# One kernel of a decoder layer: scores in two float32r parts, and work moved from the ends to beside the attention

## What was changed

- Scores: q and k are split into two parts with 12 low bits cleared in the high one (`HIGH`), staged as float32r. One head takes 64 partitions, so that two heads (`h % 2`) stand in the two halves; `ks` and `qs` hold four part products of eight channels and two rows for the maxima. The masks come in by products over 64 rows. Maxima use a ring of three banks, and units of at most 256 keys hold two heads.
- Front stage: written out per batch in the order `FRONT`; x1 and the first tap move to ScalarE, the third part goes, SP stages group 0 behind the stores of batch 0, and ScalarE clears the slots.
- Attention: VectorE's division goes (ScalarE keeps the undivided halves in `v_all`, GpSimd divides a batch at a time); projection, normalisation, router and scatter of batches 0 to 2 stand beside later groups (`BESIDE`), with GpSimd and ScalarE taking a part.
- Experts: 35 tiles instead of 36, 16 slots instead of 4; the first six (`FIRST`) are planned from batches 0 to 2 and run beside batch 3's scatter. The scattered rows hold the normalised token, x1 + x2 and the number, so each tile adds its residual, normalises (by a root from integer start and three steps) and is scattered into the output itself; the last stage goes.
- `keep_turning` puts in spare products ahead of the last batch's steps, and all loops are unrolled.

```diff
-TILES = NB * KT + NE
+TILES = NB * KT + NE - 1
+SLOTS = 16
+FIRST = 6
 REGION = NB * T + P
...
-            k = 4 if n == 128 else 2 if n == 256 else 1
-            out += [(t, 512 * chunk, n, tuple(range(h, h + k)), chunk) for h in range(0, 4, k)]
+            heads = ((0, 2), (1, 3)) if n <= 256 else ((0,), (1,), (2,), (3,))
+            out += [(t, 512 * chunk, n, h, chunk) for h in heads]
     return out
...
+def place(n, heads, h):
+
+    return h % 2, (h - heads[0]) // 2 * n
+
+
+def rows(h, k):
+
+    return slice(64 * (h % 2), 64 * (h % 2) + k)
...
-            qs.append(rb(f"qs{g}", [P, 4, T], BF16))
-            ks.append(rb(f"ks{g}", [P, 4, T], BF16))
+            qs.append(rb(f"qs{g}", [P, 2, T], F32R))
+            ks.append(rb(f"ks{g}", [P, 2, T], F32R))
...
+        FRONT = [("x", 0, 0), ("setup", 0, 1), ("x", 1, 2), ("b", 0, 3), ("b", 1, 0),
+                 ("u0", 0, 1), ("u1", 0, 2), ("u0", 1, 3), ("u1", 1, 0), ("y", 0, 1), ("y", 1, 2),
+                 ("x", 2, 3), ("b", 2, 0), ("h", 0, 3), ("x", 3, 1), ("u0", 2, 0), ("b", 3, 1),
+                 ("u1", 2, 2), ("u0", 3, 0), ("h", 1, 1), ("u1", 3, 3), ("y", 2, 2), ("y", 3, 1),
+                 ("q", 0, 0), ("qr", 0, 3), ("k", 0, 0), ("h", 2, 2), ("kr", 0, 3), ("v", 0, 1),
+                 ("q", 1, 0), ("qr", 1, 2), ("k", 1, 3), ("h", 3, 1), ("kr", 1, 0), ("v", 1, 2),
+                 ("q", 2, 1), ("qr", 2, 3), ("k", 2, 0), ("kr", 2, 2), ("v", 2, 1), ("q", 3, 3),
...
+        TURNS = NEU // 2
+        AT_MAX, AT_OUT0, AT_OUT1 = 1, 2, 7
+        PLACES = []
+        for n in range(4 * NB):
+            for i in range(TURNS):
+                PLACES += [(n, 4 * i + c) for c in range(4)]
+                if i == AT_MAX and n > 0:
+                    PLACES.append((n, MAXIMA))
+                if i == AT_OUT0 and n > 1:
+                    PLACES.append((n, OUT_0))
+                if i == AT_OUT1 and n > 1:
+                    PLACES.append((n, OUT_1))
+        PLACE = {p: i for i, p in enumerate(PLACES)}
+
+        def ring_bank(n, what):
+            return 5 + PLACE[n, what] % 3
+
+        TURN_O, PROJECT, TURN_N, LOGITS, RANKS = "turn o", "project", "turn normal", "logits", "ranks"
+        BESIDE = {}
+        for b in range(NB - 1):
+            first = 4 * b + 6
+            BESIDE[first, 1] = TURN_O, b
+            BESIDE[first, 4] = PROJECT, b
+            BESIDE[first + 2, 0] = TURN_N, b
+            BESIDE[first + 2, 2] = LOGITS, b
+            BESIDE[first + 2, 8] = RANKS, b
...
+        def stage(eng, b, g, first=False):
+
+            q_g = q_parts[b].rearrange("g r j d s t -> g r (j d) (s t)")
+            k_g = k_parts[b].rearrange("g r j d s t -> g r j d (s t)")
+            for r in range(2):
+                for c in range(2):
+                    at = 64 * r + 2 * HD * c
+                    eng.dma_start(qs[g][at:at + 2 * HD, :, :].rearrange("p s t -> p (s t)").bitcast(F32),
+                                  q_g[g, r]).then_inc(s_stage[g], 16)
+                    for m in range(2):
+                        eng.dma_start(ks[g][at + HD * m:at + HD * m + HD, :, :].rearrange("p s t -> p (s t)").bitcast(F32),
+                                      k_g[g, r, c]).then_inc(s_stage[g], 16)
+                if not first:
+                    eng.dma_start(qs[g][64 * r + KR:64 * r + KM, :, :].bitcast(F32),
+                                  zero2[:, :].unsqueeze(1).broadcast_to([2, 2, T])).then_inc(s_stage[g], 16)
...
+            for m in range(NB):
+                if m == 1:
+                    for u in range(2):
+                        sp.wait_ge(s_stored[u][0], 32)
+                    sp.wait_ge(s_clear, 1)
+                    stage(sp, 0, 0, first=True)
+                for k, dram in ((0, q_parts), (1, k_parts)):
+                    dst = dram[m].rearrange("g r j d s t -> j (g r) (d s) t")
+                    sp.wait_ge(s_high[k], m + 1)
+                    sp.dma_start(dst[0], part[k][0][m % 2][:, :]).then_inc(s_stored[k][m % 2], 16)
+                    sp.wait_ge(s_low[k], m + 1)
+                    sp.dma_start(dst[1], part[k][1][m % 2][:, :]).then_inc(s_stored[k][m % 2], 16)
...
+            def load_tile(k):
+                row = sp.value_load(tile_row[0:1, k:k + 1], min_val=0, max_val=ROWS - P)
+                if k >= SLOTS:
+                    sp.wait_ge(s_tT, k - SLOTS + 1)
+                    sp.wait_ge(s_yr, k - SLOTS + 1)
+                    sp.wait_ge(s_yst[k % SLOTS], loaded(k - SLOTS))
+                sp.dma_start(h_row[k % SLOTS][:, :], h_sorted[bass.ds(row, P), :]).then_inc(s_hrow[k % SLOTS], 16)
+
             sp.wait_ge(s_plan, 1)
+            sp.wait_ge(s_scat, 16 * (NB - 1) * CH)
+            for k in range(FIRST):
+                load_tile(k)
+            sp.wait_ge(s_plan, 2)
 
             for e in range(NE):
                 row = sp.value_load(tail[0:1, e:e + 1], min_val=0, max_val=ROWS - P)
                 sp.dma_start(h_sorted[bass.ds(row, P), :], zrow[:, e, :]).then_inc(s_tail, 16)
-            rows = [sp.value_load(tile_row[0:1, k:k + 1], min_val=0, max_val=ROWS - P) for k in range(4)]
...
+            sp.wait_ge(s_scat, 16 * NB * CH)
+            for k in range(FIRST, TILES):
+                load_tile(k)
...
+            def take_bank(n, what):
+
+                at = PLACE[n, what] - 3
+                if at < 0:
+                    return
+                m, before = PLACES[at]
+                if before == MAXIMA:
+                    pe.wait_ge(s_mn, m)
+                elif before == OUT_0:
+                    pe.wait_ge(s_on, 2 * (m - 2) + 1)
+                elif before == OUT_1:
+                    pe.wait_ge(s_on, 2 * (m - 2) + 2)
+                else:
+                    pe.wait_ge(s_mr, NMU * m + before + 1 + MR_CREDIT)
+
+            def max_pair(n, b, g, k):
+
+                t, k0, nk, heads, chunk = MAXU[2 * k]
+                m = len(heads)
+                assert MAXU[2 * k + 1][:3] == (t, k0, nk) and heads[0] % 2 == 0
+                if k == 0:
                     pe.wait_ge(s_stage[g], STAGE * (b + 1))
-                pe.wait_ge(s_mr, NMU * n + idx - 1 + MR_CREDIT)
                 diag = k0 + nk == P * (t + 1)
-                for a, h in enumerate(heads):
-                    last = mm(ps[:, bank, a * nk:(a + 1) * nk], qs[g][:, h, t * P:(t + 1) * P],
-                              ks[g][:, h, k0:k0 + nk], start=(a == 0),
-                              stop=(not diag), skip_group_check=True)
+                for a in range(m):
+                    for r in range(2):
+                        if a == 0:
+                            take_bank(n, 2 * k + r)
+                        h = MAXU[2 * k + r][3][a]
+                        last = mm(ps[:, ring_bank(n, 2 * k + r), a * nk:(a + 1) * nk],
+                                  qs[g][rows(h, KZ), h // 2, t * P:(t + 1) * P],
+                                  ks[g][rows(h, KZ), h // 2, k0:k0 + nk], start=(a == 0),
+                                  stop=(not diag), skip_group_check=True)
+                        if not diag:
+                            last.then_inc(s_ms, 1)
                 if diag:
-                    m = len(heads)
-                    o = ps[:, bank, 0:m * nk].rearrange("p (h k) -> p h k", h=m)[:, :, nk - P:nk]
-                    last = mm(o, ident_b[:, :], mask_q[:, :].unsqueeze(1).broadcast_to([P, m, P]),
-                              start=False, stop=True, skip_group_check=True)
-                last.then_inc(s_ms, 1)
+                    for c in range(2):
+                        for r in range(2):
+                            o = ps[:, ring_bank(n, 2 * k + r), 0:m * nk].rearrange("p (h k) -> p h k", h=m)
+                            last = mm(o[:, :, nk - P + 64 * c:nk - P + 64 * c + 64], mask_k[rows(r, 64), c, :],
+                                      eye_b[rows(r, 64), :].unsqueeze(1).broadcast_to([64, m, 64]),
+                                      start=False, stop=(c == 1), skip_group_check=True)
+                            if c == 1:
+                                last.then_inc(s_ms, 1)
+
...
             def exp_unit(n, g, idx):
                 half, j, q0, nq, heads = EXPU[idx]
-                pair = 2 * (idx % 2)
+                pair, m = PAIR["exp", n, idx], len(heads) // 2
                 if idx == 0:
                     pe.wait_ge(s_mrow, MROW * (n + 1))
-                pe.wait_ge(s_ex, NEU * n + idx - 1 + EX_CREDIT)
+                take_pair(("exp", n, idx))
                 diag = q0 == P * j
                 for h in heads:
                     bank, col = place(nq, heads, h)
-                    first = col == 0
-                    last = mm(ps[:, pair + bank, col:col + nq], ks[g][:, h, j * P:(j + 1) * P],
-                              qs[g][:, h, q0:q0 + nq], start=first, stop=(not diag), skip_group_check=True)
+                    last = mm(ps[:, pair + bank, col:col + nq], ks[g][rows(h, KZ), h // 2, j * P:(j + 1) * P],
```

(282 more changed lines are left out.)

1655 lines of the change are left out of this document (839 added, 816 removed), and 1 row of the table FRONT.

## The computation

```python
# _L0_attn_ref: y = causal convolution with A_bar ** k over 16 states, plus D_vec * x
x = _layernorm(x + _L0_attn_ref(x, log_A_diag, B_w, C_w, D_vec))
# _attn
h = _layernorm(x, ln_w, ln_b)
hc = conv_general_dilated(h, conv_w, ...)          # three taps, causal, one filter a channel
q, k, v = split(hc @ attn_w)                       # 16 heads of 8
q = q * cos + _rotate_half(q) * sin                # and k
scores = einsum('bqhd,bkhd->bhqk', q, k) / sqrt(D) # causal mask
y = einsum('bhqk,bkhd->bqhd', softmax(scores), v)
x = x + y @ proj_w
# _moe
h = _layernorm(x, ln_w, ln_b)
expert_idx = argmax(h @ router_w)
gate_raw, value = split(h @ expert_wv[e])          # 128 -> 2 * 512
y = gate_raw * sigmoid(gate_raw) * value @ expert_proj[e]
x = _layernorm(x + y)
```

## The kernel as it stood

| what | value |
|---|---|
| median of three runs | 1028.77 us |
| profiled execution, its own time | 1025.02 us |
| its span | 1023.2 us |
| TensorE busy (matmuls) | 813.1 us, 79% |
| VectorE busy | 610.9 us, 60% |
| ScalarE busy | 447.4 us, 44% |
| GpSimd busy | 188.6 us, 18% |
| granted TensorE clock, mean | 0.889 |

### Profiler output for the unedited kernel

One profiled execution on the slowest core, in us unless ns is written; L12 is line 12 of the kernel. 1 busy time (PEld: TensorE's weight loads), 2 busy tenths in 40 slices (PEclk: granted clock), 3 DMA queues, 4 the chain that ended last, 5 costly groups with the idle time before them and its releaser, 6 DMA issues.

```text
span 1023.2 us, 16912 instructions
## 1 busy us (share of the span) xinstructions
PE 813.1 (79%) x5289; PEld 418.0 (41%) x5290; DVE 610.9 (60%) x1281; ACT 447.4 (44%) x586; POOL 188.6 (18%) x198
## 2 busy tenths in 40 slices
PE   1765965182999999998999989999978851999950
PEld 1633832020344443443344334434445451566640
DVE  5576477382777777776777767777733253233317
ACT  2123223000665656655665556556555420455533
POOL 5016217200000000000000000000003316122232
PEclk9979888556999999999999999999988755899985
DMA  3012002341010001100110011000000001111123
GB/s 113 1 42 103 21 0 113 101 150 73 1 49 36 26 39 49 50 28 24 49 49 29 27 46 48 27 26 1 2 3 21 22 18 54 30 43 43 41 82 103
DMA packets 27286, 45.54 MB, mean 45 GB/s; under 512 B 6304, under 2 KB 18768, under 8 KB 24912
## 3 DMA queue, kind: packets, MB, share of 16 engines
q1 hardware_dynamic: 25040, 40.14, 11.2%
q0 software_dynamic: 2176, 4.48, 1.4%
HBM read 30.42 MB, written 13.39 MB: 43 GB/s over the span
## 4 chain that ended last, share of the span: by engine, by line
PE 64%; DVE 13%; issue 8%; DMA 5%; POOL 5%; ACT 3%; SPq 1%; DVEq 0%; ACTq 0%; POOLq 0%
PE ps L761 15%; PE ps L718 14%; PE ps L738 10%; PE ps L917 6%; PE ps L611 5%; PE ps L935 3%; DVE mx L1306 3%; PE ps L744 3%; PE ps L724 3%; DVE mxb L1306 2%; DMA qs<-m_part 2%; DMA qs<-zero 2%; POOL h_sorted L1607 1%; POOL tr L1546 1%; PE ps L808 1%
## 5 line engine op out<-in xcount | busy, mean ns | idle before, releaser
L1064 ACT ACTIVATE pT<-ps 128x1024 f32<-128x1024 f32 (+1 forms) x320 | 299.9, 939 | 258.7 <-PE ps L744 166.5
L1306 DVE TENSOR_REDUCE mx<-ps 128x1 f32<-128x512 f32 (+3 forms) x432 | 276.6, 668 | 124.1 <-PE ps L724 68.8
L718 PE MATMUL ps<-ks,qs 128*128 128x512 bf16 (+3 forms) x768 | 236.2, 344 | 40.0 <-DMA qs<-zero 27.3
L738 PE MATMUL ps<-qs,ks 128*128 128x512 bf16 (+3 forms) x768 | 181.8, 333 | 25.7 <-DMA qs<-m_part 18.7
L761 PE MATMUL ps<-pT,vs 128*32 128x512 f32 (+3 forms) x1536 | 169.3, 515 | 0.0
L718 PEld LDWEIGHTS ps<-ks,qs 128*128 128x128 bf16 x768 | 70.2, 99 | 205.8 <-DVE mx L1306 106.9
L1306 DVE TENSOR_REDUCE mxb<-ps 128x1 f32<-128x384 f32 (+3 forms) x176 | 107.4, 638 | 36.2 <-PE ps L724 33.5
L738 PEld LDWEIGHTS ps<-qs,ks 128*128 128x128 bf16 x768 | 64.5, 99 | 92.9 <-ACT pT L1064 26.8
L724 PE MATMUL ps<-mask_q,ident_b 128*128 128x128 bf16 (+2 forms) x352 | 89.8, 255 | 0.0
L1575 POOL TENSOR_TENSOR m_part<-m_neg,ones 32x128 bf16<-32x128 f32 x16 | 7.1, 444 | 416.4 <-ACT m_neg L1025 416.4
L917 PE MATMUL ps<-w_exp,hT_t 128*128 x144 | 71.8, 623 | 1.3 <-ACT hT_t L1100 1.3
(11 more groups left out here) (197 smaller groups left out, 852.3 us busy)
## 6 DMA issues: line engine op xcount, KB each, us to landing
qs<-q_parts SPq DMA_DIRECT2D x16, 576.0 KB
ks<-k_parts SPq DMA_DIRECT2D x48, 192.0 KB
q_parts<-part SPq DMA_DIRECT2D x12, 256.0 KB, 2.0
k_parts<-part SPq DMA_DIRECT2D x12, 256.0 KB, 2.0
h_row<-h_sorted SPq DMA_DIRECT2D x36, 64.5 KB, 1.8
xt<-in_L_attn_x_dram SPq DMA_DIRECT2D x4, 512.0 KB, 4.6
w_exp<-in_L_ffn_expert_wv_dram SPq DMA_DIRECT2D x4, 512.0 KB, 8.5
yg<-y_rows SPq DMA_DIRECT2D x4, 512.0 KB, 4.0
```

The lines of the kernel that those rows point to most:

```text
L718: last = mm(ps[:, bank, a * nk:(a + 1) * nk], qs[g][:, h, t * P:(t + 1) * P], ks[g][:, h, k0:k0 + nk], start=(a == 0), stop=(not diag), sk ...
L738: last = mm(ps[:, pair + bank, col:col + nq], ks[g][:, h, j * P:(j + 1) * P], qs[g][:, h, q0:q0 + nq], start=first, stop=(not diag), skip_ ...
L1064: A(dst, src, ACT.Exp, scale=SCALE).then_inc(s_ex, 1)
L1306: V.tensor_reduce(dst, ps[:, 6 + idx % 2, 0:m * nk].rearrange("p (h k) -> p h k", h=m), AX_X, ALU.max).then_inc(s_mr, 1)
```

## Forecast, written ahead of the run

The prediction took TensorE to bound the kernel in the attention. Its sum was 1028.8 - 87 - 3 (first group) - 60 - 25 - 36 - 3 (one tile less) - 28 = 787; it predicted 785 us, range 735 to 850.

## On the chip

Faster: a run takes 22.2% less time than it did.

The kernel after takes 799.54 us (median of four runs, 796.3 to 805.7) against 1028.94 us before, a ratio of 0.7776 (95% interval 0.7729 to 0.7823): 229 us less. The time lies in the range given. The ratios of the experiments leave out a kernel's slower runs: of the kernel with all score products in one half of the array two runs count, 979.8 and 993.8 us, and its profile is of its slowest, 1024.2 us.

The account below looks back on a forecast made before the run.

Parts of the forecast that it names:

- TensorE halved: Attention: score products of two heads side by side in the array's halves bring TensorE from 32.2 to 22 or 23 us a group.
- VectorE sets the pace at 27.5 us a group: Attention: with TensorE lighter, VectorE was to set the pace, estimated at 25 us busy and 27.5 us a group.
- 87 us from fifteen groups: Attention: the fifteen groups after the first, at 27.5 instead of 33.3 us each, were to give back about 87 us.
- The front stage: Ahead of the attention: interleaved batches and early staging remove a 16.57 us wait; attention starts near 140 instead of 200, 60 us.
- Between attention and experts: Behind the attention: 25 us less up to the last normalisation, 36 less from there to the first expert product.
- The first group: Attention's first group: a gain of 3 us, entered in the sum only.
- The end: After the last expert product: 36 us of gathering, normalising and storing become 8 row by row, 28 less.
- The rival: Attention: TensorE with less work stays at half clock, 22.5 us become 45 a group, time about 1050 us; slower given 0.05.

## Afterwards

### Why the prediction was right, and where it missed

The prediction gave 785 us with a range of 735 to 850 and a 0.94 chance of a gain; measured were 799.54. That the sum came so close is in part luck, since misses in two directions met: the front stage gave 20 us more than forecast, the attention and the end 36 us less. With the 60 us forecast for the front stage the kernel would have taken about 820. And of the attention's gain, 16 us came from a wait that the prediction had not seen.

**The main cause.** The change takes time out of four places, and no single mechanism carries it. Of the 225.8 us of span, 80.0 came from the front stage, 59.8 from fifteen groups of the attention, 64.3 from the stretch between the last maxima and the first expert product, 19.5 from the end. In the front stage it is the order of the batches and the early staging of group 0: with two batches at a time put back the kernel took 40.5 us more, with group 0 staged behind the stores of all four batches 22.6 more. In the attention it is the two halves of the array: with every score and mask product on the same 64 partitions (heads 1 and 3 computed from the data of heads 0 and 2) a plain group took 35.2 us at full clock, where the kernel before took 32.6 and the kernel after takes 28.1, and the kernel took 986.8 us instead of 799.5 (the median of 979.8 and 993.8). Without the halves the float32r parts would be a loss there. Between attention and experts it is in part the six expert tiles that run beside the last scatter: with one of them instead of six the kernel took 17.8 us more. What the projections and router steps of batches 0 to 2 give by standing beside the attention, what the lost wait in the first of the fifteen groups hangs on, and what the rewritten end gives, was not run by itself.

**TensorE halved (wrong).** The prediction had the score products in two halves of the array take half their time, and TensorE fall from 32.2 to 22 or 23 us a group. It fell to 27.8 in groups with nothing beside them (83.34 us in three). Two full-width products in two halves take 0.34 us until the next may start, where two single bf16 ones took 2 x 0.21: a fifth less, not half. On one half two float32r products took 0.58 us, so the halves give 1.7 times and not 2; and one float32r product takes 0.29 us where a bf16 one took 0.21, and its weights 186 ns to load where they took 97. The Trainium skill, page "TensorE: Matmul & The Clock Gate", section "Part 3: Packing small matmuls — row/col tiling", says that weight loads overlap running products only where the row groups differ, and gives 3.07 times for four row tiles of 32 rows. The traces agree in kind: the gain here, 1.7 times for two tiles of 64 rows, is also less than the number of tiles.

**VectorE sets the pace at 27.5 us a group (half right).** VectorE's work was 24.6 us a group, close to the 25 forecast, and a plain group took 28.1. But it isn't VectorE alone. With 75 spare reductions (40.8 us of work, 31.4 us more busy time on VectorE) the attention grew by 21.3 us; with the mask products left out, which took 27.4 us from TensorE, it shrank by 10.1. The two engines pass three banks to each other, and each owns a part of the pace.

**87 us from fifteen groups (the step that missed most).** They gave 59.8, and 16.4 of these are of another kind: the first of the fifteen took 48.6 us before and 32.2 after. Before, TensorE stood still in it for 18.7 us, until the transfer of the maxima that began at 235.14 us had landed 19.76 us later. After, that wait is gone. The prediction knew nothing of it. The other fourteen groups took 33.3 us on average, as the prediction had it, and then 30.2, not 27.5; that is 43.4 us. Of the 2.7 us a group that are missing, 0.6 are the plain group (28.1) and 2.1 mostly the work of batches 0 to 2 that now stands beside some groups, 29 us in all. The prediction had counted the router's steps as busy time of VectorE, but not the turning and projecting on TensorE, with the pairs of banks that they take from the exponentials. That this work is the cause is read from the trace, where groups without it take 28.1 us, one with turning and projecting 32.4, and one with the router's steps 35.4; it was not run by itself.

**The front stage: 60 us forecast, 80.0 measured.** The wait of 16.57 us for the first staging went, as forecast, and with it the issues ahead of it: with group 0 staged behind all four batches the first score product started 25.1 us later. With two batches at a time it started 35.7 us later, with VectorE's work about the same (91.8 and 97.2 us). If the two effects add up, 19 us are left. Less work goes with them, VectorE from 115.8 to 97.2 us and GpSimd from 70.4 to 42.8, and a granted clock of 0.97 instead of 0.87; neither was tried alone. The prediction gave 140 us for the start without pricing the gaps between the steps of a batch; it came at 120.2, with VectorE busy 81% of the time instead of 58%.

**Between attention and experts: 61 forecast, 64.3 measured.** Right in both parts. Up to the last normalisation (818.97 us before, 652.25 after) the stretch gave 27.6 us where 25 were forecast, and from there to the first expert product 36.7 where 36 were. Only batch 3's projection, choice of rows and scatter are left there, and its scatter runs beside tiles. With one tile planned ahead instead of six, the second tile started 19.9 us after the first instead of 4.6, and the kernel took 17.8 us more; the clearing of spare rows (2.73 us) and the plan of the tiles stand in that chain behind the scatter. The granted clock in the stretch rose from 0.71 to 0.93. The change also puts spare products there to keep TensorE turning, and no run shows what they give.

**The first group: 3 forecast, -0.7 measured.** The prediction gave this gain without a row for it. TensorE ran there at half clock before (0.50) and after (0.55), and was busy 25.1 and 23.3 us. VectorE's reductions don't set the pace there alone: with the mask products left out these 28.9 us became 24.8, with five spare reductions of 0.54 us they became 29.9.

**The end: 28 forecast, 19.5 measured.** The mechanism held, the size was off. After the last expert product 15.8 us are left and not 8. The last row's root is thirteen dependent steps of some 0.2 us, the last groups' roots stand in front of it on VectorE, and GpSimd issues the last scatters one in 1.28 us; the last of them has landed after 11.2 us. The other 4.6 us are GpSimd's closing instruction (its DRAIN), which began at 790.2 us and took 7.0. In the kernel before it took 8.0 us, but beside the last normalisation and stores of other engines, where it cost nothing.

**The rival.** TensorE at 1.2 GHz through the attention did not come: the granted clock was 0.97 there. It was no idle fear, though. With all products on one half it was granted 0.50 from 122.5 to 282 us and again from 467.5 to 596, and in the second stretch TensorE was busy without a break, as it had been in the 27 us at full clock before it. The attention took 200 us more in that profile, of which the work at full clock explains about 100. The Trainium skill, page "TensorE: Matmul & The Clock Gate", section "A second HAM failure mode: psum-queue depth-cycling", tells of a kernel that passes between the two rates while it cycles through banks, with small pauses. Our trace shows the passing (0.50, 1.00, 0.50, 1.00), but no pause in TensorE's busy time around the second fall, and so it doesn't show what brings it on.

### What to carry to other kernels

Before halving a product's time by packing two into the array, compare from a trace the time until the next product can start, weight loads and data type included: here a pair of float32r products saved a fifth against two of bf16. Before taking a mean over a stage as the price of a group, look at each group: here one of fifteen held an 18.7 us wait for a transfer. Moving a stage beside a busy one has a price on the busy one; price it on every engine that takes part and on the banks, not only on the one with most of its work. And where two engines pass a few banks to each other, add to one and take from the other in two runs: each may own a share of the pace.

### What was not expected of the hardware

- With all score products on one half, TensorE was granted the lower clock (0.50) for 128.5 us in which it was busy all the time, after 183 us at the higher one in which it was busy 182.8, and then got the higher one back without a pause. In the kernel after, whose products did pause (TensorE busy 436 of 454 us), the mean clock of the stage was 0.97.
- The shortest score products in halves seem bound by their weights: four of 128 columns took 0.26 us, as long as two of 384, and their four weight loads took 0.30 us.
- A transfer of one group's staging took 18.14 us in one kernel and 11.39 us in another, though in both another group's twelve transfers were issued behind it. Why they differ is open.
- GpSimd's closing instruction took 7.0 and 8.0 us in the two kernels; it costs time only where GpSimd is the last to finish.
